# A macaron transformer block: head logits by fp32 matmuls of nine rows, with q and k kept on chip

**Profiler page.** The page is one execution under the profiler, slowest core; times in us unless marked ns, Lnnn a source line. Parts: engine busy times, 40 slices in busy tenths (PEclk is TensorE's granted clock), DMA queues, the critical chain, the costliest instruction groups (busy, mean ns, idle before and its releaser), DMA issues.

```text
span 152.9 us, 4396 instructions; the slowest of 8 cores (149.2 to 152.9 us)
## 1 busy us (share of the span) xinstructions
PE 107.9 (71%) x1379; PEld 75.7 (50%) x1379; DVE 99.6 (65%) x269; ACT 78.7 (51%) x173; POOL 45.8 (30%) x119
## 2 busy tenths in 40 slices
PE   0021378488855937999999999999798787955232
PEld 0010246255544625665877777777576565733021
DVE  4799996800991852489985967896835770226870
ACT  3773327444315525538555767676778968620010
POOL 7662222400207201511313132353434212602200
PEclk9999999758999997799999999999999999995555
DMA  2588888645464663226400000000000000110001
GB/s 39 144 195 173 171 173 169 129 134 174 107 193 117 174 155 94 76 43 185 119 2 10 3 0 8 4 0 4 5 8 2 4 2 4 34 39 0 17 0 51
DMA packets 12278, 11.33 MB, mean 74 GB/s; under 512 B 7504, under 2 KB 10320, under 8 KB 12256
## 3 DMA queue, kind: packets, MB, share of 16 engines
q1 hardware_dynamic: 11968, 11.05, 29.3%
q10 hardware_dynamic: 288, 0.00, 0.1%
HBM read 5.64 MB, written 2.10 MB: 51 GB/s over the span
## 4 chain that ended last, share of the span: by engine, by line
PE 51%; issue 12%; DVE 9%; DMA 8%; ACT 7%; SPq 7%; POOL 2%; POOLq 1%; ACTq 0%; DVEq 0%
PE exp L835 16%; PE pv L835 12%; PE top L835 12%; PE misc L835 6%; SPq L471 4%; DMA q_stack<-max_T 3%; ACT probs L634 3%; PE misc L975 3%; DMA qk_scratch<-qk_parts 3%; DMA delta<-L_ffn_delta_w 2%; SPq L466 2%; ACT qk_parts L565 1%; PE misc L983 1%; POOL b_rstd L528 1%; ACT zT L565 1%
## 5 line engine op out<-in xcount | busy, mean ns | idle before, releaser
L812 DVE TENSOR_REDUCE neg_max<-top 128x2 f32<-128x768 f32 (+3 forms) x44 | 47.6, 1122 | 21.4 <-PE top L835 21.2
L634 ACT ACTIVATE probs<-exp 128x512 f32<-128x512 f32 (+1 forms) x88 | 45.2, 557 | 23.1 <-PE exp L835 22.6
L835 PE MATMUL exp<-q_stack,k_stack 128*128 128x128 bf16 x320 | 29.3, 223 | 9.5 <-DMA q_stack<-max_T 6.3
L543 POOL TENSOR_SCALAR_AFFINE_SELECT probs<-probs 128x512 f32<-128x512 f32 x32 | 20.1, 636 | 48.7 <-ACT probs L634 48.6
L835 PEld LDWEIGHTS exp<-q_stack,k_stack 128*128 128x128 bf16 x320 | 19.7, 98 | 19.0 <-issue 16.8
L835 PE MATMUL top<-k_stack,q_stack 128*128 128x512 bf16 (+3 forms) x128 | 27.4, 302 | 1.0 <-DMA k_stack<-qk_scratch 0.7
L835 PE MATMUL pv<-probs,values 128*32 128x128 f32 x640 | 23.1, 278 | 1.1 <-POOL probs L543 0.7
L835 PE MATMUL top<-causal,ident_bf 128*128 128x128 bf16 (+2 forms) x88 | 21.6, 246 | 0.0
L835 PEld LDWEIGHTS pv<-probs,values 128*32 128x32 f32 x640 | 16.2, 111 | 4.8 <-issue 3.1
L835 PEld LDWEIGHTS top<-k_stack,q_stack 128*128 128x128 bf16 x128 | 11.4, 98 | 8.2 <-issue 3.2
L835 PEld LDWEIGHTS top<-causal,ident_bf 128*128 128x128 bf16 x88 | 8.7, 98 | 0.4
(11 more groups left out here) (125 smaller groups left out, 159.6 us busy)
## 6 DMA issues: line engine op xcount, KB each, us to landing
q_stack<-qk_scratch SPq DMA_DIRECT2D x8, 288.0 KB
k_stack<-qk_scratch SPq DMA_DIRECT2D x24, 96.0 KB
q_stack<-q_stack SPq DMA_DIRECT2D x1, 1344.0 KB
k_stack<-k_stack SPq DMA_DIRECT2D x1, 1344.0 KB
qk_scratch<-qk_parts SPq DMA_DIRECT2D x3, 384.0 KB, 3.9
x_in<-L_attn_x SPq DMA_DIRECT2D x3, 128.0 KB, 2.9
qk_scratch<-qk_parts SPq DMA_DIRECT2D x2, 192.0 KB, 4.6
out<-x_in SPq DMA_DIRECT2D x3, 128.0 KB, 1.8
```

Of the source, the lines that this page charges most:

```text
L543: G.affine_select(out=own, in_=own, compare_op=ALU.is_ge, fill=0.0, base=0, pattern=[[0, HG], [1, P]], channel_multiplier=-1).then_inc(don ...
L634: nc.scalar.activation(probs[:, group % GROUPS_KEPT, start:start + width], EXP[scores.index(n) % len(EXP)][:, 0:width], ACT.Exp, scale=SCALE)\
L812: V.tensor_reduce(neg_max[:, i, heads[0]:heads[0] + BANKS_EACH * len(heads)], by_bank[:, :, 0:len(heads) * width].rearrange("p b (h k) -> ...
L835: return nc.tensor.matmul(out, lhsT, rhs, start=start, stop=True, skip_group_check=True)
```

**Old kernel.**

| | before |
|---|---|
| time, median of 3 | 155.15 us |
| span of the profiled execution | 152.9 us (cores 149.2 to 152.9) |
| TensorE busy, matmul records | 107.9 us, 1379 |
| VectorE busy | 99.6 us |
| ScalarE busy | 78.7 us |
| GpSimd busy | 45.8 us |
| DMA | 12278 packets, 11.33 MB |

**Task.**

```python
# x: (16, 512, 128) fp32, 16 heads of 8
x = x + 0.5 * ffn(layernorm(x))      # MXFP4 pseudo-quantised linear layer, 128 to 128
h = layernorm(x)
q, k, v = (h @ Wq.T, h @ Wk.T, h @ Wv.T)          # split into 16 heads of 8
logits = einsum('bhqd,bhkd->bhqk', q, k) * 8 ** -0.5
logits = where(causal_mask, -max_float, logits)
attn = exp(logits - max(logits)) / sum(...)
x = x + (attn @ v) @ Wo.T
x = x + 0.5 * ffn(layernorm(x))
```

**Change tried.** q and k are made by fp32 matmuls from weights padded with zeros, so that the heads of a group of four land at partitions 0, 32, 64 and 96, in rows 1 to 8 of each; row 0 is one in `k_stack` and takes the negated maximum in `q_stack`. Products and scores are fp32 matmuls of these nine rows, a head's in its own row group. The causal mask under the maximum is added by two small bf16 matmuls per head. The bf16 splits, the scratch tensor, its transfers and the fills of the stacks go. The single PSUM banks become one pool of four, from which the plan gives them out.

```diff
-            for n, w in enumerate((wq_dram, wk_dram)):
-                sp.dma_start(w_nat[:, n, :], w.rearrange("(h d) i -> d h i", d=DH)).then_inc(weights_loaded, 16)
...
-                    sp.dma_start(scratch[tiles].rearrange("i s n r t -> r (i s n) t"),
-                                 qk_parts[:, tiles].rearrange("r i s n t -> r (i s n) t")).then_inc(saved[n], 16)
...
-                        sp.dma_start(q_stack[0:ROWS, i].rearrange("r h t -> r (h t)"),
...
-                        sp.dma_start(k_stack[rows, i].rearrange("r h t -> r (h t)"),
...
-                    sp.dma_start(q_stack[ROWS:ROWS + PARTS, n], max_T[:, n, :]).then_inc(max_rows[n], 16)
+                    sp.dma_start(q_stack[0:P:ROW, n], max_T[:, n, :]).then_inc(max_rows[n], 16)
...
 def unit(i, u):
-            n = plan.bank_heads(i)
-            t = i % NT
-            return range(n * u, n * u + n), range(i - t, i + 1), (t + 1) * P
+            t, groups = i % NT, plan.block_groups(i)
+            return u % HG, range(u // HG * groups, (u // HG + 1) * groups), range(i - t, i + 1), (t + 1) * P
...
-                    for s in range(2):
-                        last = mm(by_kind[:, s], wT[:, s, :], zT[:, tiles], start=(s == 0))
+                    for g in range(NG):
+                        last = mm(bank[:, cols(g)], wide_wT[:, s, HG * g:HG * (g + 1)].rearrange("p j r -> p (j r)"),
+                                  zT[:, n, :], start=(g == 0))
...
-                    for m in range(BANKS_EACH):
...
-                        for j, h in enumerate(heads):
-                            mm(top[:, j * width:(j + 1) * width].rearrange("p (i t) -> p i t", t=P), q_stack[:, i, h, :],
-                               k_stack[:, keys.start:keys.stop, h, :], start=(j == 0))
...
-                        last = mm(by_tile[:, :, len(keys) - 1, :], ident_bf[:], causal[:, 0:len(heads), :], start=False)
+                    for o, g in enumerate(groups):
+                        for m in range(BANKS_EACH):
+                            r = rows(j0 + m, ROWS)
+                            mm(halves[m][:, o * width:(o + 1) * width].rearrange("p (i t) -> p i t", t=P),
+                               q_stack[r, i, g, :], k_stack[r, keys.start:keys.stop, g, :], start=(o == 0))
+                        for m in range(BANKS_EACH):
+                            r = rows(j0 + m, ROW)
+                            mm(halves[m][:, (o + 1) * width - P:(o + 1) * width], later_q[r, HALF:], later_k[r], start=False)
+                        for m in range(BANKS_EACH):
+                            r = rows(j0 + m, ROW)
+                            last = mm(halves[m][:, (o + 1) * width - HALF:(o + 1) * width], later_q[r, 0:P], later_k[r, 0:HALF],
+                                      start=False)
...
-                    for j, h in enumerate(heads):
+                    for o, g in enumerate(groups):
                         for m, key in enumerate(keys):
-                            last = mm(EXP[ring % EXP_BANKS][:, cols(j * len(keys) + m)], k_stack[:, key, h, :],
-                                      q_stack[:, i, h, :], start=(j == m == 0))
+                            last = mm(bank[:, cols(o * len(keys) + m)], k_stack[r, key, g, :], q_stack[r, i, g, :],
+                                      start=(o == m == 0))
```

More of the change, by code:

```diff
@@ L29 @@
 EXP_TERMS = 9
-TWO_ONES = float(np.array([0x3F803F80], np.uint32).view(np.float32)[0])
 TAKE, FREE = "take", "free"
@@ L99, in steps_of, with block_groups, blocks, step @@
         return [(step, n) for step, n in self.items if self.engine(step, n) == engine]
-    def bank_heads(self, tile):
+    def block_groups(self, tile):
         return max(1, 4 // (tile % self.per_batch + 1))
+    def blocks(self, tile):
+        return NG // self.block_groups(tile)
     def units(self, tile):
-        return H // self.bank_heads(tile)
+        return HG * self.blocks(tile)
     def top_units(self, tile):
         return self.units(tile) // BANKS_EACH
-    def step(self, name, n, engine, time, after=(), bank=None, use=None, least=0.0):
-        self.nodes[name, n] = dict(engine=engine, time=time, after=list(after), bank=bank, use=use, least=least,
-                                   turn=None, urgent=0.0)
+    def step(self, name, n, engine, time, after=(), use=None, held=None, least=0.0, mode="full"):
+        self.nodes[name, n] = dict(engine=engine, time=time, after=list(after), use=use, held=held, least=least,
+                                   turn=None, urgent=0.0, mode=mode, bank=None)
         return name, n
-    def chain(self, steps, n, size, bank, after, least=0.0):
+    def chain(self, steps, n, size, after, least=0.0):
+        held = None
         for name, engine, fixed, each, use in steps:
-            after = [self.step(name, n, engine, fixed + each * size, after, bank, use, least)]
+            after = [self.step(name, n, engine, fixed + each * size, after, use, held if use == FREE else None, least)]
+            if use == TAKE:
+                held = after[0]
         return after
@@ L158, in describe @@
             last = [self.step("bias_row", n, "ACT", 0.22, last)]
+        last = []
+        for n in range(LATER_STEPS):
+            last = [self.step("later", n, "Pool", 0.35, last)]
+        later = [self.step("spread", 0, "SP", 2.3, last)]
         for c, (i0, n) in enumerate(self.first):
             steps = self.normalised(FIRST, c not in FIRST_ON_ACT)
-            self.chain(steps, c, n, FIRST_BANKS[c], [], X_AT[c])
+            self.chain(steps, c, n, [], X_AT[c])
             for name, *_ in steps:
@@ L165, in describe @@
             self.also("a_y", c, *weights, ("bias_row", PARTS - 1))
-            self.also("b_qk", c, ("wT_copy", 0))
             for i in range(i0, i0 + n):
-                for part in range(1 + PARTS):
-                    self.step("load", (i, part), "SP", 0.65, [("save", c)])
+                self.chain(HEADS[:2], i, 1, [("b_zT_copy", c), ("wT_copy", 0)])
+                self.chain(HEADS[2:], i, 1, [("b_zT_copy", c), ("wT_copy", 0)])
+                for name, *_ in HEADS:
+                    self.nodes[name, i]["urgent"] = URGENT[c]
@@ L170, in describe @@
             zeros = self.step("values_zero", c, "ACT", 0.52 * n, [], least=VALUES_AT)
             ones = self.step("values_one", c, "Pool", 0.15, [zeros])
-            self.chain(VALUES, c, n, FIRST_BANKS[c], [("b_p3", c), ones])
-        tops, exps, groups = [], [], []
+            self.chain(VALUES, c, n, [("b_zT_copy", c), ("wT_copy", 1), ones])
+        tops, exps, slots = [], [], []
         for order, i in enumerate(self.attention):
             t = i % self.per_batch
-            heads, width = self.bank_heads(i), (t + 1) * P
-            cols = heads * width
+            groups, width = self.block_groups(i), (t + 1) * P
+            cols = groups * width
@@ L178, in describe @@
             for u in range(self.top_units(i)):
[L179 to L184, removed]
@@ L185, in describe @@
-            last = [self.step("maxT", i, "PE", 0.08, last, "misc", TAKE)]
-            last = [self.step("maxT_copy", i, "ACT", 0.27, last, "misc", FREE)]
+                ready = later + [("b_q_copy", i)] + [("b_k_copy", key) for key in range(i - t, i + 1)]
+                ready += tops[-TOP_UNITS:][:1] * (len(tops) >= TOP_UNITS)
+                made = self.step("products", (i, u), "PE", 0.1 + 0.00085 * cols, ready, mode="rows")
+                tops.append(self.step("top", (i, u), "DVE", 0.13 + BANKS_EACH * cols / 960, [made]))
@@ L187, in describe @@
+            last = [self.step("maxT", i, "PE", 0.12, [tops[-1]], TAKE)]
+            last = [self.step("maxT_copy", i, "ACT", 0.27, last, FREE, last[0])]
             last = [self.step("max_rows", i, "SP", 0.76, last)]
-            per_group = self.units(i) // NG
-            for g in range(NG):
-                for u in range(per_group * g, per_group * (g + 1)):
+            pv_taken = None
+            for b in range(self.blocks(i)):
+                for u in range(HG * b, HG * (b + 1)):
                     ready = last + exps[-EXP_BANKS:][:1] * (len(exps) >= EXP_BANKS)
-                    if len(exps) < EXP_BANKS:
-                        ready += [("b_v_copy", c) for c, bank in enumerate(FIRST_BANKS) if bank == f"exp{len(exps)}"]
-                    made = self.step("scores", (i, u), "PE", 0.000435 * cols, ready)
+                    made = self.step("scores", (i, u), "PE", 0.00087 * cols, ready, TAKE, mode="rows")
@@ L195, in describe @@
                     ready = [made]
[L196 to L202, removed]
@@ L203, in describe @@
-                groups.append(self.step("pv", (i, g), "PE", 0.27 * (t + 1), ready))
-            ready = [groups[-1]]
+                    if u == HG * b and len(slots) >= SLOTS:
+                        ready.append(slots[-SLOTS])
+                    exps.append(self.step("exp", (i, u), "ACT", 0.17 + cols / 1200, ready, FREE, made))
```

(135 more changed lines are left out.)

231 lines of the change are left out of this document (110 added, 121 removed).

**After the run.** The edit cost 87.3% of the run time.

The changed kernel takes 290.35 us (median, 288.19 to 290.88) against 154.93 us (153.61 to 156.18) in the same comparison: a ratio of 1.873, 95% interval 1.860 to 1.886. It was forecast at 147 us, 137 to 176.

A forecast was written before the change was run, and what follows sets the result against it. TensorE was taken to set the pace from about 60 us on; 155 - 9 (idle time filled) - 3 (shorter DMA before the scores, no splits) + 4 (projections, tiling changes) = 147 us, range 137 to 176.

The forecast's parts named there:

- Where the kernel was bound: Whole kernel: TensorE sets the pace from about 60 us on, busy 19.67 of 20 us in 80:100, but not between 30 and 60.
- The sum: Whole kernel: 155 - 9 (idle time filled) - 3 (shorter DMA, no splits) + 4 (projections, tiling) = 147 us.
- If row groups overlap as well as column groups do: Scores and products: if so, 320 blocks of each cost in fp32 what they cost in bf16.
- The strongest way to the other side: Scores: a unit stays in one row group, no overlap, about 0.2 us each, adding 40 us; near 177 us, slower 0.37.
- The saving at the start: TensorE between 30 and 60 us: no round trip through memory, scores some 10 us earlier, 9 us of idle time filled.
- The projections: Padded projections of q and k: 64 matmuls for 16, at about 0.2 us each, +10 us, partly in idle time.

**Why the prediction was wrong.**

**Main cause.** The new head matmuls are long in time (fp32) and thin in rows (nine of 128). TensorE was full and was granted little more than half its clock: 0.605 on average and 0.50 from 99 us on, against 0.918 before. Contracting nine rows instead of 128 in the kernel before, in bf16 and with nothing else changed, was enough to bring its clock to about 0.60 and its time from 155.11 to 223.1 us. (The runs do not tell nine rows from the row group of 32 partitions that holds them.) In the changed kernel, scores over all 128 partitions, the same number of matmuls and columns, brought the clock back to about 0.89 and the time from 290.35 to 243.18 us. The second factor is the type: q and k in bf16 with the nine rows kept took 175.31 us, at a clock of 0.76, so the type brought back more time than any change of rows. With fp32 kept and both products and scores over 128 rows, the clock was 0.97 and the time still 264.77 us, since the head matmuls could then no longer overlap.

**Where the kernel was bound.** It was said that TensorE sets the pace from 60 us on, at 19.67 busy of 20 us. That held, and it is why each loss on TensorE went straight into the time: VectorE stood idle ahead of its reductions for 113.3 us after, 21.4 us before.

**The clock.** The sum took every price at the clock of before and had no term for a change of it. This is the step that failed most. Span times granted clock, which counts time in full-clock microseconds, is 174 after and 140 before. At the clock of before, 174 would be about 190 us; about 98 of the 135 us between the spans are then the clock and 37 us added work. It is an estimate, and somewhat high for the clock, as other engines do not slow with it.

**"If row groups overlap as well as column groups do."** This was the condition of the sum. It priced an fp32 matmul of 128 columns at 63 ns, from `pv` (the product with the values), where four heads alternate between column groups. It did not hold for the scores (the logits made a second time, transposed), since a unit of them stays in one row group. Twelve of them took 2.26 us at full clock, 188 ns each, and 4.11 us at the low clock, 343 ns each, against 76 ns in bf16. Alternating two units in two row groups brought a score to 260 ns at the low clock, where `pv` in its four column groups takes 126 ns; their busy time went from 109.1 to 79.9 us and the kernel from 290.35 to 264.73 us. So a part of this overlap was there to be had. Four row groups in turn were not tried. The Trainium skill (TensorE: Matmul & The Clock Gate, "Part 3: Packing small matmuls — row/col tiling") says that matmuls run at the same time when they lie in different tiles of the array; the gain from alternation agrees, 27% of the busy time here.

**The strongest way to the other side.** It was named as just this serial order, at 177 us and with a chance of 0.37, on fp32 scores of about 200 ns. Its mechanism was right and its price too, 188 ns at full clock; the work of the changed kernel comes to about 190 us at the clock of before. It too took the clock as given, so its end lay 113 us under the time, and the range of 137 to 176 us held neither.

**The saving at the start.** Nine us of TensorE's idle time between 30 and 60 us were to be filled by dropping the round trip through memory, with scores some 10 us earlier. The traffic went (11.33 to 1.93 MB) and TensorE was full there, but with slower work: the first exp began at 52.3 us instead of 47.6 us. With bf16 in place of fp32 it began at 41.1 us with nine rows and at 43.7 us with 128. So the earlier start is real where TensorE has room for it, at 4 to 6 us and not 10.

**The projections.** The padded projections of q and k were to add about 10 us, 64 matmuls for 16 at 0.2 us. They took 25.1 us busy after and 7.3 us before, 18 us more. With the clock kept (bf16 and 128 rows) they took 18.8 us, 11.5 us more, so this price was near and the rest is the clock again. That run still took 167.16 us, 12 us over the kernel before; what else lies in those 12 us stays open.

**What to carry to other kernels.**

Before packing a contraction into fewer rows, ask what keeps TensorE's clock up: here a stream of nine-row matmuls had it at 0.50 although the engine showed no gap, and everything else on the engine paid too. Price an fp32 matmul from a row of them that can't overlap (245 ns here for 128 columns at full clock, three times a bf16 one), and count on overlap only where neighbours in program order lie in different row or column groups. Filling up the rows brings the clock back but takes the overlap away, 254 full-clock us for 174 here, so ask first whether the type can be narrower. Put the granted clock into the sum as a factor: span times clock says roughly how much of a change is work and how much is clock.

**What the runs showed of the hardware that was not expected.**

- TensorE busy in 20.00 of 20.00 us at a granted clock of 0.50 (nine-row fp32, and nine-row bf16 in the kernel before), and in 40.00 of 40.00 us at 1.00 with 128 rows, from 100 to 140 us of the run with fp32 and 128 rows:

```profile
100.00:140.00 40.00, 40.00 (x355) 29.70 (x356) 11.58 (x12) 12.59 (x25) 3.17 (x5) 1.00 0.01 2
```

- Two row groups of nine rows in turn did not lift it: 0.62 to 0.64.
- Rows of zeros did not keep it down: in the changed kernel with 128 rows, at least 92 of the partitions of q and k hold only zeros, and the clock was 1.00 from 100 to 140 us.
- Two row groups in turn give less than four column groups: 260 ns and 126 ns for an fp32 matmul of 128 columns, both at a clock of 0.50.
- The clock takes untouched work with it: 24 records of `pv` took 1.51 us at the low level and 0.86 us at the high one.
